# Fifteen expert tiles moved into the routing steps of a perceiver block with sixteen experts

## The chip, the cores and the metric

The kernel runs on one core of a Trainium2 chip. The metric is the time of one execution on the device in microseconds (us). The engines are TensorE (PE; its weight loads are listed apart as PEld), VectorE (DVE), ScalarE (ACT), GpSimd (POOL) and SyncE (SP, which here only issues DMAs). Each engine runs its own instructions in order; semaphores connect them.

## The reference

Input x has 128 sequences of 32 tokens, 256 wide: 4096 tokens. Three layers follow one another: a cross-attention over 257 context rows, a self-attention block with a small "qubit" feed-forward, and a mixture of experts. The change concerns the third and the end of the second:

```
c  = layernorm(x)                               # 4096 tokens x 256
scores = sigmoid(c @ gate_w.T)                  # 16 experts
combine = scores of the best 8 of (scores + expert_bias), divided by their sum, x 2.826
y  = sum over e of combine[:, e] * ((silu(c @ w_gate[e].T) * (c @ w_up[e].T)) @ w_down[e].T)
y += (silu(c @ shared_gate_w.T) * (c @ shared_up_w.T)) @ shared_down_w.T
out = x + y
```

Every token goes through all 16 experts and through the shared one, which the kernel treats as expert 0 with weight 1, so there are 17 experts.

## The kernel before, in words

The program is a row of phases with a barrier between each two: `phase_attend` (cross-attention), `phase_blocks` (self-attention), `phase_qubits`, `phase_route`, `phase_experts`. In each phase every engine has one instruction stream, written out by hand as a loop over steps; the order inside a step is the order of the calls in that loop. The `s[...]` semaphores count finished results, and `wait_ge` makes an engine wait for a count.

`phase_route` (L1302) works on pairs of 128-token groups, 16 pairs (`N2`), in a loop of 19 steps (`N2 + LAST`). For pair i, PE transposes the qubit values (`turn_qubits`, L1424), ACT copies them (`qubits_out`, L1471), PE multiplies them into the feed-forward result (`feed`, L1432), DVE adds the residual and takes statistics (`feed_out`, `centre`), then ends the layer norm (`outer`, L1529) and takes the next one's statistics (`outer_statistics`). POOL makes the deviations. Two steps later ACT normalises (`normalise_last`, L1478), PE transposes c (`turn`, L1442), ACT copies it twice (`c_out`: `c_t`, L1485, and the high part `c_hi`, L1486), DVE makes the low part (`low`, L1544), PE forms the gate scores (`gates`, L1451), ACT applies Sigmoid (`scores`, L1492), and DVE and POOL choose the best eight (`choose`, `keep`, `combine`, L1571). The banks `ff_ps` and `c_ps` are double; six of PSUM's eight banks are used. `convert` (L1574) splits the weights of expert 0 into a high and a low part on DVE; the other expert loaded here, expert 1, is split in the next phase.

`phase_experts` (L1604) has 17 x 8 = 136 jobs, one for each expert and each tile of 512 tokens, expert by expert. Each job has two halves of the inner width. A half is six products of 512 columns into a gate bank and six into an up bank (`hidden`, L1657: high by high, low by high, high by low, two blocks of the contraction each), Silu on ACT (L1697), their product on DVE (`gated`, L1723), and its split into a high part on ACT (`high`, L1691) and a low part on DVE (`low`, L1730). `down` (L1672) is 24 products of 256 columns for the job before, and `add` (L1739) adds the four results to `y_all`, which is the buffer `q_all`, with the routing weight as factor. Gate, up and down banks are double. The weights of expert e+1 are split by DVE during tiles 2 to 4 of expert e (L1710, L1714), and SP loads an expert as soon as its raw buffer is free (L1636).

Of the kernel before, what the change touches and what calls it, by code (L numbers as in the profile page):

```python
# [31 lines left out]
TILES = NT // TILE  # L32
CHUNKS = TILE // P
# [1268 lines left out]
def phase_route(nc, t, w, x1_dram):  # L1302

    with ExitStack() as ctx:
# [31 lines left out]

        qe_ps = bank(pb, "qe_ps")
# [4 lines left out]
        raw_in = sem("raw_in_f")  # L1342
# [4 lines left out]
            "score_out", "select_out", "best_out", "struck_out", "chosen_out", "kept_out", "sum_out", "inv_out", "comb_out")}  # L1347

        N2 = G // 2
        LAST = 3  # L1350
        in_range = lambda i: 0 <= i < N2
# [3 lines left out]
        with nc.Block() as block:  # L1355
            @block.sync
            def _(sp):
                def load(i):
                    if i >= 3:
                        sp.wait_ge(s["x2_out"], 2 * (i - 2))  # L1360
                    sp.dma_start(x1[:, i % 3], x1_dram[tokens(i), :].rearrange("(j p) d -> p j d", p=P)).then_inc(x1_in[i % 3], 16)

                load(0)
                for e in range(2):
                    sp.dma_start(t["raw"][:, e], w["experts"][e:e + 1]).then_inc(raw_in, 16)
                for i in range(1, N2):
                    load(i)
                sp.wait_ge(raw_in, 32)
# [50 lines left out]
            def _(pe):  # L1419
# [7 lines left out]
                def feed(i):  # L1427
                    pe.wait_ge(s["qe_out"], i + 1)
                    if i >= 2:
                        pe.wait_ge(s["y_out"], i - 1)  # L1430
                    for j in range(2):
                        mm = nc.tensor.matmul(ff_ps[i % 2][:, D * j:D * (j + 1)], qe_t[:, i % 2, j, :], t["w_ff"][0:32, :], start=True, stop=True)  # L1432
                    mm.then_inc(s["ff_sum"], 1)

                def turn(i):
                    pe.wait_ge(s["c_out"], 2 * (i + 1))
                    if i >= 2:
                        pe.wait_ge(s["lo_out"], i - 1)
                        pe.wait_ge(s["c_t_out"], i - 1)
                    for k in range(KT):  # L1440
                        for j in range(2):
                            mm = nc.tensor.transpose(c_ps[i % 2][:, 2 * P * k + P * j:2 * P * k + P * (j + 1)], c[:, i % 2, j, P * k:P * (k + 1)], t["ident"][:])  # L1442
                    mm.then_inc(s["c_turned"], 1)
# [10 lines left out]

                turn_qubits(0)
                feed(0)
                for i in range(N2 + LAST):
                    if in_range(i - 2):
                        turn(i - 2)
                        gates(i - 2)  # L1460
                    if in_range(i + 1):
                        turn_qubits(i + 1)
                        feed(i + 1)

            @block.scalar
            def _(act):
# [14 lines left out]
                def c_out(i):  # L1481
                    act.wait_ge(s["c_turned"], i + 1)
                    if i >= 2:
                        act.wait_ge(s["gate_sum"], i - 1)
                    nc.scalar.copy(c_t[:, i % 2].rearrange("p k n -> p (k n)"), c_ps[i % 2][:]).then_inc(s["c_t_out"], 1)  # L1485
                    nc.scalar.copy(t["c_hi"][:, :, tokens(i)], c_ps[i % 2][:].rearrange("p (k n) -> p k n", k=KT)).then_inc(s["hi_out"], 1)  # L1486
# [6 lines left out]

                qubits_out(0)
                for i in range(N2 + LAST):
                    if in_range(i - 2):
                        normalise_last(i - 2)
                        c_out(i - 2)
                        scores(i - 2)
                    if in_range(i + 1):  # L1500
                        qubits_out(i + 1)

            @block.vector
            def _(dve):
                def feed_out(i):
                    dve.wait_ge(s["ff_sum"], i + 1)
                    nc.vector.tensor_tensor(y[:, i % 2].rearrange("p j d -> p (j d)"), ff_ps[i % 2][:], flat(t["q_all"][:, pair(i), :]), ALU.add)\
# [34 lines left out]
                def low(i):  # L1542
                    dve.wait_ge(s["hi_out"], i + 1)
                    nc.vector.tensor_tensor(t["c_lo"][:, :, tokens(i)], c_ps[i % 2][:].rearrange("p (k n) -> p k n", k=KT), t["c_hi"][:, :, tokens(i)].bitcast(F32), ALU.subtract)\  # L1544
# [29 lines left out]
                def convert(which):  # L1574
                    dve.wait_ge(raw_in, 32)
                    high, low_part = t["w_hi"][:, 0, which], t["w_lo"][:, 0, which]
                    nc.vector.tensor_copy(high, t["raw"][:, 0, which]).then_inc(s["w_hi_out"], 1)
                    dve.wait_ge(s["w_hi_out"], which + 1)
                    nc.vector.tensor_tensor(low_part, t["raw"][:, 0, which], high.bitcast(F32), ALU.subtract).then_inc(s["w_lo_out"], 1)

                dve.wait_ge(s["cleared"], 1)
                for i in range(N2 + LAST):
                    if in_range(i - 1):
# [9 lines left out]
                    if i == 0:  # L1593
                        convert(0)
                    if i == N2:
                        convert(1)
                        convert(2)
                    if in_range(i - 2):
                        low(i - 2)
                    if in_range(i - 3):  # L1600
                        combine(i - 3)


def phase_experts(nc, t, w, out):  # L1604


    with ExitStack() as ctx:
# [20 lines left out]
        JOBS = EXPERTS * TILES  # L1628

        with nc.Block() as block:  # L1630
            @block.sync
            def _(sp):
                for e in range(2, EXPERTS):
                    if e >= 3:
                        sp.wait_ge(s["w_lo_out"], 3 * (e - 2))
                    sp.dma_start(raw[:, e % 2], w["experts"][e:e + 1]).then_inc(w_in[e % 2], 16)  # L1636
                for tl in range(TILES):
                    j = NE * TILES + tl
# [6 lines left out]
            def _(pe):  # L1645
                def hidden(j, half):
                    e, tl, u = j // TILES, j % TILES, 2 * j + half
                    inner = slice(P * half, P * (half + 1))
                    span = slice(tl * TILE, (tl + 1) * TILE)
                    for which, ps, free, done in ((0, gate_ps, "silu_out", "gate_sum"), (1, up_ps, "h_out", "up_sum")):  # L1650
                        if e:
                            pe.wait_ge(s["w_lo_out"], 3 * (e - 1) + which + 1)
# [8 lines left out]
                def down(j):  # L1661

                    e = j // TILES
                    if e:
                        pe.wait_ge(s["w_lo_out"], 3 * e)
# [37 lines left out]
            def _(dve):  # L1703
                def convert(e, which):

                    if which == 0 and e >= 2:
                        dve.wait_ge(w_in[e % 2], 16 * (e // 2))
                    if e >= 2:
                        dve.wait_ge(s["y_sum"], 2 * TILES * (e - 1))
                    nc.vector.tensor_copy(w_hi[:, e % 2, which], raw[:, e % 2, which]).then_inc(s["w_hi_out"], 1)  # L1710

                def convert_rest(e, which):
                    dve.wait_ge(s["w_hi_out"], 3 * (e - 1) + which + 1)
# [18 lines left out]
                def add(j):  # L1732
                    e, tl = j // TILES, j % TILES
                    if e:
# [6 lines left out]

                for j in range(JOBS):
                    e, tl = j // TILES, j % TILES
# [6 lines left out]
                    low(2 * j)  # L1750
                    if 2 <= tl < 5 and e + 1 < EXPERTS:
# [131 lines left out]
```

## Time and profile before

| | us |
|---|---|
| median of 3 runs | 2055.7 |
| lowest and highest of them | 2047.47, 2063.12 |
| the profiled execution | 2053.32 |
| its span on the core | 2051.5 |
| PE busy | 1932.0 (94%) |
| DVE busy | 1279.3 (62%) |
| ACT busy | 775.6 (38%) |
| POOL busy | 336.1 (16%) |
| mean granted clock of PE | 0.953 |
| routing, from its first PE instruction to the experts' first | 777.1 to 893.9 |

All other views are of the one profiled execution. Its page gives the busy time of each engine, the granted clock of PE (PEclk: 1.00 is 2.4 GHz, 0.50 is 1.2 GHz) and the chain of work that ended last; the trace can be asked for single instructions in order of time, for busy time by stretches, and for who waited for whom. Times are from the start of the span. A row of the form "x6" stands for that many instructions merged; where it has a length, it is that of the whole group. An end of a PE instruction is modelled, so differences of starts are the safer reading.

### The profile page before, as it was taken

The numbers are of one execution on the slowest core, as the hardware profiler recorded it, in microseconds if no ns is written. First come the engines' busy times: TensorE is split into PE (matmuls) and PEld (weight loads), VectorE is DVE, ScalarE is ACT, GpSimd is POOL, SyncE is SP. The second block draws the span as 40 slices with busy tenths as digits, with TensorE's granted clock in tenths as the row PEclk, the third lists the DMA queues.
The fourth block names the chain that finished last, engine by engine and source line by source line (L and its number), as shares of the span: only waits on it lengthen the run. The fifth ranks groups of instructions, "written<-read, shape, count | busy, mean of one in ns | idle before, by whom it ended". The sixth has DMA issues, their size and how long they took to land.

```text
span 2051.5 us, 40761 instructions
## 1 busy us (share of the span) xinstructions
PE 1932.0 (94%) x15672; PEld 1503.8 (73%) x15672; DVE 1279.3 (62%) x3130; ACT 775.6 (38%) x1382; POOL 336.1 (16%) x617
## 2 busy tenths in 40 slices
PE   4899989889999986889999999999999999999998
PEld 2444444357777764568888888888888888888887
DVE  4877877726877867965555555555555555555554
ACT  2666666625555533432222222222222222222222
POOL 4555555211222213410000000000000000000000
PEclk9999999978999985579999999999999999999999
DMA  5554554110110102100000000000000000000002
GB/s 174 157 153 145 156 164 141 30 55 23 33 33 23 33 13 77 37 16 17 16 16 1 16 16 16 1 17 16 16 1 16 16 16 1 16 16 1 1 11 73
DMA packets 68367, 91.33 MB, mean 45 GB/s; under 512 B 10448, under 2 KB 44368, under 8 KB 67920
## 3 DMA queue, kind: packets, MB, share of 16 engines
q1 hardware_dynamic: 46672, 50.85, 8.4%
q10 hardware_dynamic: 21504, 37.88, 5.7%
q8 instruction: 126, 2.06, 0.4%
q14 instruction: 65, 0.53, 0.1%
HBM read 73.59 MB, written 14.73 MB: 43 GB/s over the span
## 4 chain that ended last, share of the span: by engine, by line
PE 56%; issue 0%; DVE 0%; DVEq 0%
PE y_ps L1672 19%; PE gate_ps L1657 19%; PE up_ps L1657 19%; DVE q_all L1739 0%; DVEq L1630 0%
## 5 line engine op out<-in xcount | busy, mean ns | idle before, releaser
L1697 ACT ACTIVATE silu<-gate_ps 128x512 f32<-128x512 f32 x272 | 162.4, 597 | 843.9 <-PE gate_ps L1657 843.9
L1723 DVE TENSOR_TENSOR h<-up_ps,silu 128x512 f32<-128x512 f32 x272 | 188.0, 691 | 452.2 <-PE up_ps L1657 452.2
L1672 PE MATMUL y_ps<-w_hi,h_hi 128*128 128x256 f32 x1088 | 307.6, 283 | 1.6 <-issue 1.6
L1672 PE MATMUL y_ps<-w_lo,h_hi 128*128 128x256 f32 x1088 | 307.4, 283 | 0.0
L1672 PE MATMUL y_ps<-w_hi,h_lo 128*128 128x256 f32 x1088 | 307.4, 282 | 0.0
L1739 DVE SCALAR_TENSOR_TENSOR q_all<-y_ps,comb_all,q_all 128x256 f32<-128x256 f32 x544 | 237.8, 478 | 73.1 <-PE y_ps L1672 72.2
L490 DVE TENSOR_REDUCE top<-s_ps 128x1 f32<-128x257 f32 x512 | 196.6, 414 | 74.9 <-PE s_ps L240 73.8
L1672 PEld LDWEIGHTS y_ps<-w_hi,h_hi 128*128 128x128 f32 x1088 | 207.7, 191 | 7.7 <-issue 1.8
L1672 PEld LDWEIGHTS y_ps<-w_lo,h_hi 128*128 128x128 f32 x1088 | 207.4, 191 | 6.7
L1672 PEld LDWEIGHTS y_ps<-w_hi,h_lo 128*128 128x128 f32 x1088 | 208.1, 191 | 0.0
L359 ACT ACTIVATE probs<-t_ps 128x512 f32<-128x512 f32 x256 | 153.7, 604 | 83.2 <-PE t_ps L249 78.0
L1730 DVE TENSOR_TENSOR h_lo<-h,h_hi 128x512 fp32r<-128x512 f32 x272 | 185.1, 681 | 0.0
L1657 PE MATMUL gate_ps<-c_hi,w_hi 128*128 128x512 f32 x544 | 170.4, 394 | 3.2 <-PEq L54 3.2
L1657 PE MATMUL gate_ps<-c_hi,w_lo 128*128 128x512 f32 x544 | 172.0, 398 | 0.0
L1657 PE MATMUL gate_ps<-c_lo,w_hi 128*128 128x512 f32 x544 | 171.7, 397 | 0.0
L1657 PE MATMUL up_ps<-c_lo,w_hi 128*128 128x512 f32 x544 | 171.5, 397 | 0.0
L1657 PE MATMUL up_ps<-c_hi,w_lo 128*128 128x512 f32 x544 | 171.0, 396 | 0.0
L1657 PE MATMUL up_ps<-c_hi,w_hi 128*128 128x512 f32 x544 | 169.4, 392 | 0.0
L1691 ACT CAST h_hi<-h 128x512 fp32r<-128x512 f32 x272 | 166.2, 611 | 1.0 <-DVE h L1723 1.0
L240 PEld LDWEIGHTS s_ps<-k_stack,q_stack 128*128 128x128 bf16 x512 | 41.7, 98 | 117.4 <-DVE top L490 85.0
L240 PE MATMUL s_ps<-k_stack,q_stack 128*128 128x257 bf16 x512 | 111.9, 280 | 14.8 <-DVE top L490 9.2
L1657 PEld LDWEIGHTS gate_ps<-c_lo,w_hi 128*128 128x128 f32 x544 | 103.1, 189 | 24.6
(224 smaller groups left out, 3065.0 us busy)
## 6 DMA issues: line engine op xcount, KB each, us to landing
ctx_sb<-in_ctx_t ACTq DMA_DIRECT2D x32, 1028.0 KB, 6.6
raw<-in_experts SPq DMA_DIRECT2D x17, 768.0 KB, 4.2
parts_scratch<-kv_parts SPq DMA_DIRECT2D x96, 64.5 KB
k_stack<-parts_scratch SPq DMA_DIRECT2D x64, 96.8 KB
x_sb<-in_x ACTq DMA_DIRECT2D x32, 128.0 KB, 2.8
x_c<-in_x SPq DMA_DIRECT2D x16, 256.0 KB, 2.9
x_scratch<-x_b SPq DMA_DIRECT2D x16, 256.0 KB, 2.2
x_f<-x_scratch SPq DMA_DIRECT2D x16, 256.0 KB, 2.6
```

The lines of the kernel that those rows point to most:

```text
L240: nc.tensor.matmul(s_ps[:, n % SB, 0:KEYS], q_stack[:, g % QR, b, 4 * blk:4 * blk + 4, :].rearrange("p h t -> p (h t)"), k_stack[:, g % KR ...
L359: nc.scalar.activation(probs[:, g % 2, b, c, :], t_ps[:, n % 2, :], ACT.Exp).then_inc(s["exp_out"], 1)
L490: nc.vector.tensor_reduce(top[:, b, blk:blk + 1], s_ps[:, n % SB, 0:KEYS], AX, ALU.max).then_inc(s["top_out"], 1)
L1657: mm = nc.tensor.matmul(ps[u % 2][:], wp[:, e % 2, which, k, inner], t[cp][:, k, span], start=(i == 0), stop=(i == len(terms) - 1))
L1672: mm = nc.tensor.matmul(y_ps[j % 2][:, c, :], hp[:, 2 * (j % 2) + half, P * c:P * (c + 1)], wp[:, e % 2, 2, half, :], start=(i == 0), stop ...
L1691: nc.scalar.copy(h_hi[:, u % 4], h[:, u % 2]).then_inc(s["hi_out"], 1)
L1697: nc.scalar.activation(silu[:, u % 2], gate_ps[u % 2][:], ACT.Silu).then_inc(s["silu_out"], 1)
L1723: nc.vector.tensor_tensor(h[:, u % 2], up_ps[u % 2][:], silu[:, u % 2], ALU.mult).then_inc(s["h_out"], 1)
L1730: nc.vector.tensor_tensor(h_lo[:, u % 4], h[:, u % 2], h_hi[:, u % 4].bitcast(F32), ALU.subtract).then_inc(s["lo_out"], 1)
L1739: nc.vector.scalar_tensor_tensor(t["y_all"][:, g, :], y_ps[j % 2][:, c, :], t["comb_all"][:, g, e:e + 1], t["y_all"][:, g, :], ALU.mult, A ...
```

## The change

In `phase_route`, steps 4 to 18 each take one expert job, n = step - 4. Job n is expert n % 2 on tile n // 2, so the fifteen jobs are tiles 0 to 7 of expert 0 and tiles 0 to 6 of expert 1. A job's gate and up groups and the Silu, the product, the split and the adds that follow are put between the instructions of the routing step on PE, ACT and DVE; its `hidden` waits for `silu_out` (gate bank) or `h_out` (up bank) of the half before and has the same products as L1657; its `down`, with those of L1672, comes in the next step and its adds in the one after. To have banks for this, `ff_ps` and `c_ps` become single, and one bank each is taken for gate and up and two for down: all eight are in use. Expert 0 and 1 are both split in steps 0 to 3, the high parts on ACT, the low parts on DVE. SP loads experts 2 and 3 after pair 6. On DVE `low` moves ahead of `outer_statistics`; on PE `turn_qubits` moves ahead of `gates` and `feed` behind them; on ACT `scores` moves behind `qubits_out`. `phase_experts` does the other 121 jobs, begins with the last tile of expert 1 and splits expert 2 at its start.

```diff
+EARLY_JOBS = 2 * TILES - 1
...
-        ff_ps = [bank(pb, f"ff_ps{p}") for p in range(2)]
-        c_ps = [bank(pb, f"c_ps{p}") for p in range(2)]
+        ff_ps = bank(pb, "ff_ps")
+        c_ps = bank(pb, "c_ps")
         gate_ps = bank(pb, "gate_ps")
+        hidden_gate_ps = bank(pb, "hidden_gate_ps")
+        hidden_up_ps = bank(pb, "hidden_up_ps")
+        down_ps = pb("down_ps", [P, CHUNKS, D], F32)
...
+        AHEAD = 4
+        is_job = lambda n: 0 <= n < EARLY_JOBS
...
@@ phase_route, SP @@
                 for i in range(1, N2):
                     load(i)
+                    if i == 6:
+                        sp.wait_ge(s["w_lo_out"], 6)
+                        sp.dma_start(t["raw"][:, 0], w["experts"][2:3]).then_inc(next_in, 16)
+                        sp.dma_start(t["raw"][:, 1], w["experts"][3:4]).then_inc(next_in, 16)
...
@@ phase_route, PE @@
                 def feed(i):
                     pe.wait_ge(s["qe_out"], i + 1)
-                    if i >= 2:
-                        pe.wait_ge(s["y_out"], i - 1)
+                    if i:
+                        pe.wait_ge(s["y_out"], i)
                 def turn(i):
                     pe.wait_ge(s["c_out"], 2 * (i + 1))
-                    if i >= 2:
-                        pe.wait_ge(s["lo_out"], i - 1)
-                        pe.wait_ge(s["c_t_out"], i - 1)
+                    if i:
+                        pe.wait_ge(s["lo_out"], i)
+                        pe.wait_ge(s["c_t_out"], i)
+                def hidden(u, which, ps, free, done):
+                    n, half = u // 2, u % 2
+                    e, tl = n % 2, n // 2
+                    pe.wait_ge(s["w_lo_out"], 3 * e + which + 1)
+                    pe.wait_ge(s["lo_out"], 2 * tl + 2)
+                    if u:
+                        pe.wait_ge(s[free], u)
...
+                def down(n):
+                    pe.wait_ge(s["h_lo_out"], 2 * n + 2)
+                    if n:
+                        pe.wait_ge(s["added"], CHUNKS * n)
...
                 for i in range(N2 + LAST):
+                    n = i - AHEAD
+                    if is_job(n):
+                        hidden_gate(2 * n)
                     if in_range(i - 2):
                         turn(i - 2)
-                        gates(i - 2)
+                    if is_job(n):
+                        hidden_up(2 * n)
                     if in_range(i + 1):
                         turn_qubits(i + 1)
+                    if in_range(i - 2):
+                        gates(i - 2)
+                    if is_job(n):
+                        hidden_gate(2 * n + 1)
+                    if in_range(i + 1):
                         feed(i + 1)
+                    if is_job(n):
+                        hidden_up(2 * n + 1)
+                    if is_job(n - 1):
+                        down(n - 1)
+                down(EARLY_JOBS - 1)
...
@@ phase_route, ACT @@
+                def gate_silu(u):
+                    act.wait_ge(s["hidden_gate_sum"], u + 1)
+                    if u >= 2:
+                        act.wait_ge(s["h_out"], u - 1)
+                def high(u):
+                    act.wait_ge(s["h_out"], u + 1)
                 for i in range(N2 + LAST):
                     if in_range(i - 2):
                         normalise_last(i - 2)
+                    if is_job(n):
+                        gate_silu(2 * n)
+                    if in_range(i - 2):
                         c_out(i - 2)
-                        scores(i - 2)
                     if in_range(i + 1):
                         qubits_out(i + 1)
+                    if in_range(i - 2):
+                        scores(i - 2)
+                    if is_job(n):
+                        high(2 * n)
+                        gate_silu(2 * n + 1)
+                        high(2 * n + 1)
+                    if i < 3:
+                        convert_high(2 * i // 3, 2 * i % 3)
+                        convert_high((2 * i + 1) // 3, (2 * i + 1) % 3)
...
@@ phase_route, DVE @@
                 for i in range(N2 + LAST):
                     if in_range(i - 1):
                         outer(i - 1)
                     if in_range(i):
                         feed_out(i)
+                    if is_job(n - 2):
+                        add(n - 2)
+                    if is_job(n):
+                        gated(2 * n)
+                    if in_range(i - 2):
+                        low(i - 2)
                     if in_range(i - 1):
                         outer_statistics(i - 1)
+                    if is_job(n):
+                        hidden_low(2 * n)
                     if in_range(i - 3):
                         choose(i - 3)
                     if in_range(i):
                         centre(i)
-                    if i == 0:
-                        convert(0)
-                    if i == N2:
-                        convert(1)
-                        convert(2)
-                    if in_range(i - 2):
-                        low(i - 2)
+                    if is_job(n):
+                        gated(2 * n + 1)
                     if in_range(i - 3):
                         combine(i - 3)
+                    if is_job(n):
+                        hidden_low(2 * n + 1)
+                    if 1 <= i < 4:
+                        convert_low((2 * i - 2) // 3, (2 * i - 2) % 3)
+                        convert_low((2 * i - 1) // 3, (2 * i - 1) % 3)
+                add(EARLY_JOBS - 2)
+                add(EARLY_JOBS - 1)
...
@@ phase_experts @@
-        JOBS = EXPERTS * TILES
+        JOBS = EXPERTS * TILES - EARLY_JOBS
+        expert = lambda j: 1 + (j + TILES - 1) // TILES
+        tile = lambda j: (j + TILES - 1) % TILES
...
@@ phase_experts, DVE @@
+                for which in range(2):
+                    convert(2, which)
+                    convert_rest(2, which)
                 for j in range(JOBS):
                     gated(2 * j)
                     if j:
                         low(2 * j - 1)
+                    if j == 0:
+                        convert(2, 2)
...
```

## Rows read from the trace of the kernel before

**Rows 1.** chain of waits, 893 to 985 us: start, length, engine, product.

```profile
893.93 2.90 PE gate_ps L1657 x6
896.83 1.53 PE up_ps L1657 x6
898.36 1.39 PE gate_ps L1657 x6
...
906.73 2.87 PE y_ps L1672 x24
...
982.81 2.87 PE y_ps L1672 x24
```

**Rows 2.** busy time by windows: window, length, engines (instructions), PEclk, DMA share, GB/s.

```profile
820.00:840.00 20.00, 16.62 (x57) 11.45 (x57) 18.10 (x90) 8.07 (x18) 8.56 (x25) 0.50 0.14 41
1000.00:1100.00 100.00, 100.00 (x570) 87.53 (x569) 54.77 (x103) 25.62 (x47) 0.00 (x0) 1.00 0.05 17
```

**Rows 3.** timeline, PE, self-attention stage at full clock: start, length, engine, line, product, count.

```profile
715.67 1.99 PE L769 MATMUL vt_q_ps<-a_t,wq_self_c 128*128 128x256 f32 x8
717.50 1.89 PE L748 MATMUL x_k_ps<-w_concat_c,an_t 128*128 128x256 f32 x8
...
724.34 0.66 PE L756 MATMUL turn_ps<-ident,a 128*128 128x128 f32 x4
724.83 0.60 PE L880 MATMUL vt_q_ps<-ident,q_all 128*128 128x128 f32 x4
...
729.35 1.04 PE L890 MATMUL u_qm_ps<-w_m,v_t 128*128 128x8 f32 x8
730.25 1.97 PE L761 MATMUL x_k_ps<-a_t,wk_self_c 128*128 128x256 f32 x8
```

**Rows 4.** page, costliest groups: the job's work on ACT and DVE.

```profile
L1697 ACT ACTIVATE silu<-gate_ps 128x512 f32<-128x512 f32 x272 | 162.4, 597 | 843.9 <-PE gate_ps L1657 843.9
L1723 DVE TENSOR_TENSOR h<-up_ps,silu 128x512 f32<-128x512 f32 x272 | 188.0, 691 | 452.2 <-PE up_ps L1657 452.2
...
L1739 DVE SCALAR_TENSOR_TENSOR q_all<-y_ps,comb_all,q_all 128x256 f32<-128x256 f32 x544 | 237.8, 478 | 73.1 <-PE y_ps L1672 72.2
...
L1730 DVE TENSOR_TENSOR h_lo<-h,h_hi 128x512 fp32r<-128x512 f32 x272 | 185.1, 681 | 0.0
...
L1691 ACT CAST h_hi<-h 128x512 fp32r<-128x512 f32 x272 | 166.2, 611 | 1.0 <-DVE h L1723 1.0
```

**Rows 5.** timeline, DVE, one routing step; in brackets the idle time before.

```profile
836.00 0.88 DVE L1529 SCALAR_TENSOR_TENSOR q_all<-yn,rstd_f,x_f 128x256 f32<-128x256 f32 x2
...
842.56 0.88 DVE L1529 SCALAR_TENSOR_TENSOR q_all<-yn,rstd_f,x_f 128x256 f32<-128x256 f32 x2
843.80 0.69 DVE L1507 TENSOR_TENSOR y_f<-ff_ps,q_all 128x512 f32<-128x512 f32 x1 [0.36 <-PE ff_ps L1432]
```

**Rows 6.** timeline, ACT: table loads, self-attention stage and start of the experts.

```profile
712.29 1.28 ACT L996 ACT_TABLE_LOAD   x1
713.58 0.23 ACT L996 ACTIVATE root<-n 128x32 f32<-128x32 f32 x1
...
893.90 1.28 ACT L1697 ACT_TABLE_LOAD   x1 [2.92 <-PEq L54]
```

**Rows 7.** timeline, first routing steps, DVE and PE.

```profile
783.76 0.43 DVE L1577 CAST w_hi<-raw 128x512 fp32r<-128x512 f32 x1 [0.70 <-DMA raw<-in_experts]
...
804.34 1.11 PE L1442 MATMUL c_ps<-ident,c 128*128 128x128 f32 x4
```

**Rows 8.** timeline, DVE: routing's last instruction.

```profile
893.02 0.19 DVE L1571 SCALAR_TENSOR_TENSOR comb_all<-kept,inv_f 128x32 f32<-128x32 f32 x1
```

**Rows 9.** busy time by windows, self-attention stage, and a PE row inside the first.

```profile
460.00:480.00 20.00, 19.73 (x210) 16.69 (x212) 10.88 (x25) 9.36 (x15) 3.40 (x4) 0.76 0.09 27
540.00:560.00 20.00, 19.52 (x369) 15.62 (x369) 15.86 (x37) 11.65 (x20) 6.19 (x7) 1.00 0.10 29
...
472.47 2.46 PE L718 MATMUL u_qm_ps<-wm_c,w_t_c 128*128 128x8 f32 x16
```

More of the change, by code:

```diff
@@ L1506, in feed_out @@
                     dve.wait_ge(s["ff_sum"], i + 1)
-                    nc.vector.tensor_tensor(y[:, i % 2].rearrange("p j d -> p (j d)"), ff_ps[i % 2][:], flat(t["q_all"][:, pair(i), :]), ALU.add)\
+                    nc.vector.tensor_tensor(y[:, i % 2].rearrange("p j d -> p (j d)"), ff_ps[:], flat(t["q_all"][:, pair(i), :]), ALU.add)\
                         .then_inc(s["y_out"], 1)
@@ L1572, in combine, with convert_low @@
                                                    ALU.mult, ALU.mult).then_inc(s["comb_out"], 1)
[L1574 to L1579, printed above, removed]
+                def convert_low(e, which):
+                    dve.wait_ge(s["w_hi_out"], 3 * e + which + 1)
+                    nc.vector.tensor_tensor(t["w_lo"][:, e, which], t["raw"][:, e, which], t["w_hi"][:, e, which].bitcast(F32), ALU.subtract)\
+                        .then_inc(s["w_lo_out"], 1)
@@ new lines, in gated, with hidden_low @@
+                def gated(u):
+                    dve.wait_ge(s["hidden_up_sum"], u + 1)
+                    dve.wait_ge(s["silu_out"], u + 1)
+                    if u >= 2:
+                        dve.wait_ge(s["h_hi_out"], u - 1)
+                        dve.wait_ge(s["h_lo_out"], u - 1)
+                    nc.vector.tensor_tensor(h[:, u % 2], hidden_up_ps[:], silu[:, u % 2], ALU.mult).then_inc(s["h_out"], 1)
+                def hidden_low(u):
+                    n = u // 2
+                    dve.wait_ge(s["h_hi_out"], u + 1)
+                    if n >= 2:
+                        dve.wait_ge(s["down_sum"], 2 * (n - 1))
+                    nc.vector.tensor_tensor(h_lo[:, u % 4], h[:, u % 2], h_hi[:, u % 4].bitcast(F32), ALU.subtract).then_inc(s["h_lo_out"], 1)
@@ new lines, in add @@
+                def add(n):
+                    e, tl = n % 2, n // 2
+                    if e:
+                        dve.wait_ge(s["added"], CHUNKS * n)
+                        dve.wait_ge(s["comb_out"], 2 * tl + 2)
+                    for c in range(CHUNKS):
+                        g = CHUNKS * tl + c
+                        dve.wait_ge(s["down_sum"], 2 * n + 1 + c // 2)
+                        nc.vector.scalar_tensor_tensor(t["y_all"][:, g, :], down_ps[:, c, :], t["comb_all"][:, g, e:e + 1],
+                                                       t["y_all"][:, g, :], ALU.mult, ALU.add).then_inc(s["added"], 1)
@@ L1646, in hidden @@
                 def hidden(j, half):
-                    e, tl, u = j // TILES, j % TILES, 2 * j + half
+                    e, tl, u = expert(j), tile(j), 2 * j + half
                     inner = slice(P * half, P * (half + 1))
@@ L1732, in add @@
                 def add(j):
-                    e, tl = j // TILES, j % TILES
-                    if e:
+                    e, tl = expert(j), tile(j)
+                    if j >= TILES:
                         dve.wait_ge(s["y_out"], CHUNKS * (j - TILES + 1))
@@ L1750, in _ @@
                     low(2 * j)
+                    if j == 0:
+                        convert_rest(2, 2)
                     if 2 <= tl < 5 and e + 1 < EXPERTS:
```

79 lines of the change are left out of this document (56 added, 23 removed).

## The prediction

> **What bounds the kernel now.** The chain of waits was read first. From 893.9 us to the end it is TensorE (PE) and nothing else: one expert tile (a job) is 24 products of 512 columns (two groups of six into the gate bank, two into the up bank, 1.40 us a group) and 24 into the down bank (2.87 us), and from 906.73 to 982.81 us nine jobs pass, 8.454 us each [rows 1]. The busy table for 1000 to 1100 us says what this leaves: PE 100% busy at granted clock 1.00, VectorE (DVE) 55%, ScalarE (ACT) 26% [rows 2]. Ahead of it lies routing, from 777.1 to 893.9 us, 116.8 us long, where it is the other way round: in 820 to 840 us DVE is busy 18.10 of 20 us, PE sits at clock 0.50, the lower of its two levels (1.2 GHz), ACT is busy 8.07 us and GpSimd 8.56 us [rows 2]. A routing step lasts 6.56 us (L1529 at 836.00 and 842.56), and DVE idles 0.36 us in it [rows 5]. So routing is DVE's stage with PE nearly free, the experts are PE's stage with DVE half free, and the reader should see that the change lays 15 of the 136 jobs under routing.
>
> **What is removed.** The experts run 121 jobs instead of 136: 15 x 8.454 = 126.8 us off the chain [rows 1]. Their first two groups took 2.90 and 1.53 us instead of 1.40 each, since PE came from routing at clock 0.50; 1.6 us more goes if PE now arrives busy [rows 1]. Removed in sum: 128.4 us.
>
> **What a routing step becomes, PE.** The job's 8.45 us stay. The step's own products must be priced at the full clock, from the same shapes in the self-attention stage [rows 3]: the turn of c, four transposes, 0.49 us (724.34 to 724.83); the gates, eight narrow products, 0.90 us (729.35 to 730.25); feed, half of an eight-product group of 256 columns, 1.83/2 = 0.91 us (715.67 to 717.50); the qubits' two transposes no row shows at full clock: between nothing and another 0.49, I take half of a turn, 0.25, as they are half as many. Sum 2.55, so PE needs 11.0 us a step. At 1.2 GHz it would be twice that.
>
> **DVE.** Routing's part is 6.56 - 0.36 = 6.20 us [rows 5]. The job adds two gated products (0.691), two low parts (0.681) and four adds (0.478): 4.66 us [rows 4]. Sum 10.86. Two waits come in. hidden_low(2n+1) waits for ACT's high (0.61), which waits for gated(2n+1); combine covers some 0.5 of it, 0.1 to 0.2 shows. hidden_low(2n) waits for high(2n), which on ACT stands behind scores and a table load; laid out in order, with HG(2n) at 0 on PE: the turn ends at 1.9, the second group at 3.3, qubits and gates at 4.5; ACT does the two copies of c, the qubits' copy by 4.1, the load by 5.4, scores by 5.6, high by 6.3. DVE has gated(2n) at 3.5, then low and outer_statistics, and would be ready at 5.7. So between 0 and 0.6 us, less the later DVE comes. DVE: 11.0 to 11.6 us.
>
> **ACT.** 8.07 us in 20 us is 2.65 us a step [rows 2]. Added: two silu (0.597) and two high copies (0.611), 2.42 us [rows 4], and table loads. Silu behind Sigmoid needed a load of 1.28 us at 893.90 [rows 6]. In the new order Sigmoid stands between the two Silus of every step, so there are one or two loads a step, depending on whether Silu's table holds Sigmoid; I take two, as in the self-attention stage each change of function costs one every time, 2.57 us. Sum 7.6 us, under 11. In the row at 712.29 the next activation begins at 713.58, 0.01 us behind the load [rows 6]. The Trainium skill ("ScalarE: Activation LUTs", What ACT_TABLE_LOAD costs) asks some 1.38 us of drain more for each switch, 2.66 us in all; the trace does not show it here. By the skill's figure silu(2n+1) would end at 11.0 instead of 8.3, the next c would come about 1.1 us late to its turn, a step would be about 12.4 us and the sum 16 us higher than mine.
>
> **GpSimd** has 2.8 us of work a step and no more than now; its results are used a step later, so at 11 us a step it is further from the path than before. **SP's queue**: the loads of experts 2 and 3 stand behind pair 6's load and wait for the sixth w_lo, done by step 3; pair 7 is used at step 8, so their transfer has three steps of cover. Were the cover gone, step 8 would wait for 1.5 MB once, under 9 us. The single banks add waits on turn, feed and both hidden groups, but each is released by an instruction that now stands early in DVE's or ACT's order (y at the front, low ahead of the statistics); in the layout above none comes later than PE does. I take 11.3 us a step, between 11.0 (PE alone) and 12.6 (both DVE waits in full and another 1 us).
>
> **The start.** Before, PE's step 4 begins at 804.34 [rows 7]. DVE loses convert(0) with its wait in step 0 (0.70 + 0.43 + 0.69 = 1.8 us [rows 4, 7]) and gets six low parts in steps 1 to 3 (6 x 0.68 = 4.1 us); the six high copies go to ACT. PE gains: the qubits' transposes now stand ahead of the gates, so feed(3) no longer waits behind the first Sigmoid load. I put job 0's start at 802.5, between 801 and 806. Step 4 has no down group (-2.9) and begins at 1.2 GHz (+1.6 for the job, +0.3 for the rest): 10.3. Eleven full steps: 124.3. Steps 16 and 17 have neither feed nor qubits: 2 x 10.1. Step 18 is the job alone, 8.7. Last down 2.9; its last adds about 1.2; from the last DVE instruction to the experts' first product 0.7 (893.21 to 893.93) [rows 1, 8]. Together routing ends at 802.5 + 10.3 + 124.3 + 20.2 + 8.7 + 2.9 + 1.9 = 970.8 instead of 893.9: 76.9 us added. The conversion of expert 2 ahead of the first gated (2.2 us on DVE) lies under the first two groups (2.8 us).
>
> **Sum:** -128.4 + 76.9 = -51.5 us. The profiled execution took 2053.3 us, 2.4 under the median of the three runs: 2001.8, so about **2002 us**, 2.6% less. The three runs spread over 0.8%, so 1% is about what tells a change from none.
>
> **Rivals.** (A) The step becomes a loop of waits between PE, ACT and DVE, as single banks leave no slack and every tile crosses the three engines twice. For it: DVE and PE are within 0.3 us of each other, so any delay of one shows. Against: no wait in the layout stands on PE's path. At 13.0 us a step, 15 x 1.7 = 26 us more: 2028.
>
> (B) Slower: the clock. Everything above holds only at 2.4 GHz. For it: routing sits at 0.50 although PE counts as 83% busy [rows 2], and at 460 to 480 us the mean is 0.76 with PE 98.6% busy; it fell while PE ran 2.46 us of narrow products, eight columns each, on a weight load each [rows 9]. Routing's gates are of that kind. Against: they last 0.9 us here, between wide groups, and such mixes held 1.00 at 540 to 560 us [rows 9]. The point that decides: the gain is gone when a step takes 11.3 + 51.5/15 = 14.7 us, that is at a mean clock of 11.0/14.7 = 0.75. At 0.65 it is 16.9 us a step, +84 us: 2086; wholly at 0.50, 22 us a step, 2163. The Trainium skill speaks for this rival ("TensorE: Matmul & The Clock Gate", A second HAM failure mode: psum-queue depth-cycling): a kernel that goes round its accumulation banks idles for moments between groups so often that the clock keeps changing level; no row here shows it with wide groups.
>
> (C) The same through a clock of 0.76, as at 460 to 480 us: 14.5 us a step, 2050, within 1%.
>
> **Chances.** Forecast (11.0 to 12.6 us a step, 1995 to 2022) 0.80; A 0.10; C 0.05; B 0.05. Of A a tenth ends within 1% (over 2035). Faster by over 1% 0.89, within 1% 0.06, slower 0.05. The range takes in the forecast's bounds, the start's two ends and A: 1993 to 2028; C and B are left out.
>
> **What would show it.** Right: starts of L1529's successor some 11.3 us apart from step 5 on; PEclk 1.00 from about 805 us; PE near full in the routing windows; 32 table loads of 1.28 us or so; the experts' first product near 971 us at full clock, and 8.45 us a job from there. Wrong: a clock under 1.00 in steps 5 to 15 (B, C); PE idle time ended by silu or h (A); the experts beginning later than 985 us; a job in the experts dearer than before.

## The result, and the profile after

The changed kernel took 2003.3 us (median of 4 runs, 1998.7 to 2010.6) against 2058.8 us beside it: ratio 0.9745, 95% interval 0.9717 to 0.9772. Forecast were 2002 us and a ratio of 0.974. Run again with twenty-three runs of the kernel before beside it, it gave 0.9745 once more (0.9720 to 0.9771).

The profiled execution took 2010.6 us, the longest of the four. It entered routing at 784.27 us, the kernel before at 777.16; these 7.1 us arose ahead of anything that was changed. All lengths below are therefore counted from routing's first PE instruction (L1440, 784.27).

The busy table of the kernel after, by stretches of routing and one of the experts, answers to [rows 2] (window, length, busy time and instructions of PE, PEld, DVE, ACT, POOL, then PEclk, DMA share, GB/s):

```profile
800.00:820.00 20.00, 17.16 (x64) 13.12 (x64) 15.55 (x56) 12.05 (x23) 7.42 (x18) 0.60 0.26 95
840.00:860.00 20.00, 20.00 (x118) 16.61 (x117) 17.89 (x68) 12.92 (x22) 5.77 (x16) 1.00 0.10 28
1000.00:1100.00 100.00, 100.00 (x566) 87.32 (x565) 55.78 (x106) 26.57 (x48) 0.00 (x0) 1.00 0.05 17
```

Routing is now PE's stage: in 840 to 860 us PE is busy 20.00 of 20 us at clock 1.00, where it had 16.62 at 0.50, and from 834.65 to 970 us it never idles. DVE has 17.89 and ACT 12.92. Only the first steps, to about 815 us, are still run at 1.2 GHz.

One full step on PE, from the timeline (start, length, line, product):

```profile
868.29 0.62 PE L1480 MATMUL hidden_gate_ps<-c_hi,w_hi 128*128 128x512 f32 x2
...
869.67 0.60 PE L1458 MATMUL c_ps<-ident,c 128*128 128x128 f32 x4
870.03 0.71 PE L1480 MATMUL hidden_up_ps<-c_hi,w_hi 128*128 128x512 f32 x2
...
871.51 0.38 PE L1440 MATMUL qe_ps<-ident,qe_all 128*32 128x128 f32 x2
871.73 0.96 PE L1467 MATMUL gate_ps<-gate_f,c_t 128*128 128x16 f32 x8
872.54 0.71 PE L1480 MATMUL hidden_gate_ps<-c_hi,w_hi 128*128 128x512 f32 x2
...
874.12 1.12 PE L1448 MATMUL ff_ps<-w_ff,qe_t 32*128 32x256 f32 x4
875.17 0.74 PE L1480 MATMUL hidden_up_ps<-c_hi,w_hi 128*128 128x512 f32 x2
...
876.68 0.28 PE L1499 MATMUL down_ps<-w_hi,h_hi_f 128*128 128x256 f32 x1
...
879.50 0.62 PE L1480 MATMUL hidden_gate_ps<-c_hi,w_hi 128*128 128x512 f32 x2
```

From the first gate group at 868.29 to the next step's at 879.50 there are 11.21 us without an idle bracket: gate 1.38, turn 0.36, up 1.48, qubits 0.22, gates 0.81, gate 1.58, feed 1.05, up 1.51, down 2.82. The job alone is 8.77 of it, the rest 2.44.

The same step on ACT and on DVE:

```profile
872.31 1.28 ACT L1555 ACT_TABLE_LOAD   x1
873.60 0.20 ACT L1555 ACTIVATE score<-gate_ps 128x32 f32<-128x32 f32 x1
...
874.32 1.28 ACT L1565 ACT_TABLE_LOAD   x1
875.62 0.60 ACT L1565 ACTIVATE silu_f<-hidden_gate_ps 128x512 f32<-128x512 f32 x1
```

```profile
870.12 1.63 DVE L1694 SCALAR_TENSOR_TENSOR q_all<-down_ps,comb_all,q_all 128x256 f32<-128x256 f32 x4
871.71 0.69 DVE L1677 TENSOR_TENSOR h_f<-hidden_up_ps,silu_f 128x512 f32<-128x512 f32 x1
872.32 0.68 DVE L1636 TENSOR_TENSOR c_lo<-c_ps,c_hi 128x512 fp32r<-128x512 f32 x1
...
874.34 0.72 DVE L1684 TENSOR_TENSOR h_lo_f<-h_f,h_hi_f 128x512 fp32r<-128x512 f32 x1 [0.39 <-ACT h_hi_f L1572]
...
876.88 0.69 DVE L1677 TENSOR_TENSOR h_f<-hidden_up_ps,silu_f 128x512 f32<-128x512 f32 x1 [0.22 <-PE hidden_up_ps L1480]
```

ACT loads a table twice a step, 1.28 us each, and the next activation starts right at the load's end. DVE waits 0.39 us for ACT's high part and 0.22 us for PE's up group. Four adds take 1.62 us in a row.

The start and the end of routing, and the chain behind it, which answers to [rows 1] and [rows 7]:

```profile
811.76 1.22 PE L1480 MATMUL hidden_gate_ps<-c_hi,w_hi 128*128 128x512 f32 x2
```

```profile
977.13 0.88 DVE L1694 SCALAR_TENSOR_TENSOR q_all<-down_ps,comb_all,q_all 128x256 f32<-128x256 f32 x2 [0.48 <-PE down_ps L1499]
```

```profile
978.75 1.63 PE gate_ps L1786 x6
980.38 1.40 PE up_ps L1786 x6
981.78 1.40 PE gate_ps L1786 x6
```

Job 0 begins at 811.76, still at 1.2 GHz. Routing's last DVE instruction ends at 978.01, the experts' first product starts at 978.75, and its group takes 1.63 us where it took 2.90. Each later job takes 8.45 us as before (998.63 to 1007.08 in the chain).

| piece of routing, us | forecast | measured |
|---|---|---|
| routing's start to job 0 | 25.3 | 27.5 |
| step 4 | 10.3 | 10.4 |
| steps 5 to 15 | 124.3 | 123.0 |
| steps 16 and 17 | 20.2 | 19.3 |
| step 18, last down, adds, barrier | 13.5 | 14.3 |
| routing | 193.6 | 194.5 |
| added to the 116.8 of before | 76.9 | 77.7 |
| taken from the experts | 128.4 | 128.2 |

The 128.2 are fifteen jobs of 8.454 us and the 1.4 us that the experts' first two groups got shorter (4.43 to 3.03).

The line of steps 5 to 15 hides two misses. Step 5 took 12.48 us (822.17 to 834.65), since PE waited in it for ACT's c:

```profile
824.76 0.66 PE L1458 MATMUL c_ps<-ident,c 128*128 128x128 f32 x4 [1.05 <-ACT c L1541]
```

Step 15 took 9.63 us, as it has no feed and no qubits. Only the nine steps between them, 6 to 14, take 11.21 us each.

So -128.2 + 77.7 = -50.5 us by the two profiles, and -50.5 + 7.1 ahead of routing gives the 2053.3 to 2009.9 us that the two executions show within 0.7.

### The profile page after: what moved, and what is told of

Same layout as the page of the kernel before. It is cut to its first block, busy times and chain, and to the rows that moved or that the text cites. A ratio compares the mean times of both kernels' runs of the same rounds, so it can differ in the third digit from the quotient of the medians.

```text
span 2008.2 us, 40748 instructions
## 1 busy us (share of the span) xinstructions
PE 1893.5 (94%) x15622; PEld 1479.4 (74%) x15672; DVE 1277.9 (64%) x3124; ACT 815.8 (41%) x1416; POOL 340.7 (17%) x617
## 4 chain that ended last, share of the span: by engine, by line
PE 51%; issue 0%; DVE 0%; DVEq 0%
PE y_ps L1801 17%; PE gate_ps L1786 17%; PE up_ps L1786 17%; DVE q_all L1868 0%; DVEq L1760 0%
## 5 line engine op out<-in xcount | busy, mean ns | idle before, releaser
L1852 DVE TENSOR_TENSOR h<-up_ps,silu 128x512 f32<-128x512 f32 x242 | 167.5, 692 | 397.2 <-PE up_ps L1786 397.2
L1801 PE MATMUL y_ps<-w_hi,h_hi 128*128 128x256 f32 x968 | 273.6, 283 | 1.6 <-issue 1.6
L1801 PE MATMUL y_ps<-w_lo,h_hi 128*128 128x256 f32 x968 | 273.5, 283 | 0.0
L1801 PE MATMUL y_ps<-w_hi,h_lo 128*128 128x256 f32 x968 | 273.5, 282 | 0.0
L1868 DVE SCALAR_TENSOR_TENSOR q_all<-y_ps,comb_all,q_all 128x256 f32<-128x256 f32 x484 | 211.7, 479 | 65.4 <-PE y_ps L1801 64.6
L1801 PEld LDWEIGHTS y_ps<-w_hi,h_hi 128*128 128x128 f32 x968 | 184.8, 191 | 7.1 <-issue 1.8
L1801 PEld LDWEIGHTS y_ps<-w_lo,h_hi 128*128 128x128 f32 x968 | 184.5, 191 | 6.0
L1801 PEld LDWEIGHTS y_ps<-w_hi,h_lo 128*128 128x128 f32 x968 | 185.1, 191 | 0.0
L1859 DVE TENSOR_TENSOR h_lo<-h,h_hi 128x512 fp32r<-128x512 f32 x242 | 164.9, 681 | 0.0
L1786 PE MATMUL gate_ps<-c_lo,w_hi 128*128 128x512 f32 x484 | 152.3, 396 | 0.0
```

The lines of the kernel that those rows point to most:

```text
L1786: mm = nc.tensor.matmul(ps[u % 2][:], wp[:, e % 2, which, k, inner], t[cp][:, k, span], start=(i == 0), stop=(i == len(terms) - 1))
L1801: mm = nc.tensor.matmul(y_ps[j % 2][:, c, :], hp[:, 2 * (j % 2) + half, P * c:P * (c + 1)], wp[:, e % 2, 2, half, :], start=(i == 0), stop ...
L1852: nc.vector.tensor_tensor(h[:, u % 2], up_ps[u % 2][:], silu[:, u % 2], ALU.mult).then_inc(s["h_out"], 1)
L1859: nc.vector.tensor_tensor(h_lo[:, u % 4], h[:, u % 2], h_hi[:, u % 4].bitcast(F32), ALU.subtract).then_inc(s["lo_out"], 1)
L1868: nc.vector.scalar_tensor_tensor(t["y_all"][:, g, :], y_ps[j % 2][:, c, :], t["comb_all"][:, g, e:e + 1], t["y_all"][:, g, :], ALU.mult, A ...
```

## The experiments

The theory from the profile: a full step is PE's work and nothing else, and DVE's loop comes next, some 0.3 us behind (10.9 us). Rivals: a loop of waits through DVE and ACT sets the 11.21 us; or PE alone does and the others have much to spare. Then: the single banks cost nothing; the clock stays up only because every step has a job. Step lengths below are differences of the starts of the first gate group (of the turn of c where there are no jobs), read from one profile each; in the full steps from step 6 on they repeat to 0.02 us (0.04 in e_dve_plus3). e_gates_half was run last, when the 10.30 us of e_down_less were known; it stands first because it tests the main claim.

**e_same.** No edit.

> The changed kernel again, as the control for the runs beside it. Expected: 0.974 to 0.975 of the kernel before, a routing step of 11.2 us, routing (first PE instruction to the experts' first product) 194 to 195 us.

Measured: 2002.9 us (5 runs), routing 194.46 us, a step of 11.21. Routing began at 772.51 in it. The routing of two executions thus agrees within 0.02 us while what lies ahead differs by 11.8 us. These 11.8 us are the whole difference of the two (1999.1 and 2010.6 us), which is why the experiments are judged by the trace.

That routing agrees so closely is partly chance. Its first steps do not repeat like the later ones: in the five traces whose edits touch nothing before step 4 (the changed kernel, e_same, e_down_less, e_every_second, e_second_filled) job 0 begins 27.5, 27.5, 28.2, 26.7 and 27.5 us after routing's start. A difference of 1 us in job 0's start, or in routing's length, therefore tells nothing.

**e_gates_half: less work on PE.**

```diff
-                        for k in range(KT):
+                        for k in range(1):
                             mm = nc.tensor.matmul(gate_ps[:, NE * j:NE * (j + 1)], ...
```

> Leaves out half of the gate products (the second block of the contraction), 0.4 to 0.45 us of PE in each step, so the gate scores are others. Theory (PE sets the step at 11.21 us, the loop through DVE at 10.30): PE's saving comes off in full, a step of 10.75 to 10.85 us, PE busy throughout. Rival (a loop through ACT or DVE sets it): 11.2 us.

```profile
854.03 0.62 PE L1480 MATMUL hidden_gate_ps<-c_hi,w_hi 128*128 128x512 f32 x2
...
864.80 0.62 PE L1480 MATMUL hidden_gate_ps<-c_hi,w_hi 128*128 128x512 f32 x2
```

A step of 10.77 us, 0.44 less, the whole of what was taken: the gates take 0.37 us (857.47 to 857.84) instead of 0.81. PE stays busy 40.00 of 40 us (840 to 880). PE set the step.

**e_down_less: much less work on PE.**

```diff
-                        terms = [... for half in range(2) for hp, wp in ((h_hi, "w_hi"), (h_hi, "w_lo"), (h_lo, "w_hi"))]
+                        terms = [... for half in range(2) for hp, wp in ((h_hi, "w_hi"),)]
```

> Leaves out 16 of the 24 products of each down group inside routing (the low-part terms; the experts' phase is whole), 1.91 us of PE in each full step of 11.21. Theory (PE sets the step, and DVE's own loop, about 10.9 us with the hand-offs to ACT, is right behind it): a step of 10.7 to 11.0 us, PE idle 1.4 us or more in it. Rival 1 (PE alone, the other engines have the 10% to spare that their busy share shows): 9.3 to 10.2 us. Rival 2 (the step was DVE's all along): 11.2 us.

The timeline on PE and the busy table for 840 to 880 us:

```profile
860.20 0.62 PE L1480 MATMUL hidden_gate_ps<-c_hi,w_hi 128*128 128x512 f32 x2
...
862.52 0.66 PE L1458 MATMUL c_ps<-ident,c 128*128 128x128 f32 x4 [0.78 <-ACT c L1541]
...
870.50 0.62 PE L1480 MATMUL hidden_gate_ps<-c_hi,w_hi 128*128 128x512 f32 x2
```

```profile
840.00:880.00 40.00, 36.89 (x193) 28.28 (x193) 38.27 (x143) 30.04 (x48) 11.88 (x29) 1.00 0.09 28
```

Of 1.91 us only 0.91 came off: a step of 10.30 us, in which PE waits 0.78 us for c from ACT, and DVE is busy 38.27 of 40 us. This is the next bound, between what theory (10.7 to 11.0) and rival 1 (9.3 to 10.2) said: DVE's loop is 10.30 us, 0.9 us behind PE.

**e_dve_plus1 and e_dve_plus3: more work on DVE.**

```diff
+                    if is_job(n):
+                        for _r in range(1):      # 3 in the other
+                            nc.vector.tensor_tensor(idle[:, _r], nought[:], nought[:], ALU.subtract)
                     if in_range(i):
                         centre(i)
```

> Adds one idle 128x512 subtraction (about 0.6 us) to DVE in each step with a job, ahead of centre. Theory (DVE's loop is about 0.3 us behind PE): a step of 11.4 to 11.6 us. Rival 1 (DVE has 1 us to spare): 11.2 us. Rival 2 (DVE sets the step): 11.8 us.

> Adds three of these idle subtractions (about 1.8 us) to DVE in each step with a job. Theory: a step of 12.5 to 12.8 us (loop of 10.9 plus 1.8). Rival 1: 11.9 to 12.1. Rival 2: 13.0. [...]

```profile
L1721 DVE TENSOR_TENSOR idle_f<-nought_f 128x512 f32<-128x512 f32 x8 | 5.5, 684 | 0.0
```

```profile
855.02 0.62 PE L1482 MATMUL hidden_gate_ps<-c_hi,w_hi 128*128 128x512 f32 x2
...
866.23 0.62 PE L1482 MATMUL hidden_gate_ps<-c_hi,w_hi 128*128 128x512 f32 x2
```

```profile
855.78 0.62 PE L1482 MATMUL hidden_gate_ps<-c_hi,w_hi 128*128 128x512 f32 x2
...
867.92 0.62 PE L1482 MATMUL hidden_gate_ps<-c_hi,w_hi 128*128 128x512 f32 x2
```

One subtraction of 0.68 us changed nothing: 11.21 us. Three made it 12.16, that is 10.30 + 3 x 0.62. Both fit a DVE loop of 10.30 us and a PE bound of 11.21; the theory's 0.3 us of room was wrong, it is 0.9. The clock stayed at 1.00.

**e_no_tables: the two table loads away.**

```diff
-ACT.Sigmoid
+ACT.Tanh
```

> Sigmoid is replaced by Tanh in the gate scores, which computes other scores; if Silu's table holds Tanh, the two table loads of 1.28 us in each step go. Theory (the loads lie beside PE's work): ACT 2.6 us less busy a step, the step unchanged at 11.2 us, the kernel within 0.1% of the changed one. Rival (ACT's chain holds up hidden_low and gated): a step of 10.8 to 11.0 us. If the loads stay, nothing is told.

```profile
840.00:880.00 40.00, 40.00 (x235) 33.15 (x235) 35.27 (x131) 17.11 (x36) 12.03 (x30) 1.00 0.07 21
```

No load is left in the steps; ACT has 17.11 us in 40 instead of 26.41 in the changed kernel, and a step takes 11.22 us (858.21 to 869.43) as before. 2002.3 us. The loads cost nothing here.

**e_no_jobs: routing's new order and single banks, without the jobs.**

```diff
-EARLY_JOBS = 2 * TILES - 1
+EARLY_JOBS = 0
```

(and the experts' phase with all 136 jobs, expert 2 split during expert 1)

> The changed routing without any job: single banks, the new order and the splits on ACT and DVE stay, all 136 jobs run in the experts' phase. Theory (the single banks cost nothing, since each is released early in the order): a step of 6.2 to 6.6 us as before, routing 116 to 120 us, the kernel within 0.2% of the one before. Rival (single banks turn the step into a loop between PE, ACT and DVE): a step of 7 us or more, routing over 124 us, 0.4% or more slower than before.

Measured: ratio 1.0017 (0.9995 to 1.0040), routing 123.1 us instead of 116.8, a step of 6.72 us instead of 6.56. Neither bound was met: theory's 6.6 is exceeded, the rival's 7 not reached. The turn on PE now waits:

```profile
841.18 1.12 PE L1458 MATMUL c_ps<-ident,c 128*128 128x128 f32 x4 [1.04 <-ACT c L1540]
...
847.89 1.11 PE L1458 MATMUL c_ps<-ident,c 128*128 128x128 f32 x4 [1.03 <-ACT c L1540]
```

**e_single_old: the kernel before with single banks only.**

```diff
-        ff_ps = [bank(pb, f"ff_ps{p}") for p in range(2)]
-        c_ps = [bank(pb, f"c_ps{p}") for p in range(2)]
+        ff_ps = [bank(pb, "ff_ps")] * 2
+        c_ps = [bank(pb, "c_ps")] * 2
```

(and the waits for `y_out`, `lo_out` and `c_t_out` one step closer)

> The kernel before with single ff_ps and c_ps banks and the waits that belong to them, nothing else. Theory (the single banks are free in either order, and the 0.16 us a step that the changed routing costs without jobs is its order): a step of 6.56 us, routing 116.8 us. Rival (the single banks are what it costs): a step of 6.7 us or more.

Measured: a step of 6.56 us, routing 117.5 us (0.7 more), ratio 1.0015 (0.9997 to 1.0032):

```profile
833.11 1.11 PE L1442 MATMUL c_ps<-ident,c 128*128 128x128 f32 x4
...
839.67 1.11 PE L1442 MATMUL c_ps<-ident,c 128*128 128x128 f32 x4
```

The banks are free in the steps of the old order. That leaves the new order for the 0.16 us a step (the splits are done by step 3), and the wait in e_no_jobs is for ACT's c, not for a bank; the new order with double banks was not run, so this is argued and not shown. In steps with a job PE hides it.

**e_every_second: eight jobs, one in every second step.**

```diff
-EARLY_JOBS = 2 * TILES - 1
+EARLY_JOBS = TILES
...
+        job = lambda i: (i - AHEAD) // 2 if (i - AHEAD) % 2 == 0 else None
...
-                    e, tl = n % 2, n // 2
+                    e, tl = 0, n
```

> Only the eight tiles of expert 0 run in routing, one in every second step from step 4; the experts' phase does the other 128 jobs. Theory (a job costs in routing what it adds to the engine that sets the pace, here DVE): a pair of steps takes 2 x 6.2 + 4.7 = 17.1 to 17.7 us, routing about 160 us, the kernel 26 to 30 us (1.3 to 1.4%) faster than before, and 22 to 28 us slower than the changed one. Rival (with PE only three quarters busy the granted clock falls between the jobs): mean PEclk under 0.8 in the steps, a pair over 19 us, and a gain under 15 us.

Measured: ratio 0.9963 (0.9946 to 0.9980). Seven microseconds were gained, not the 26 to 30 of the theory. Routing is 177.4 us. The busy table and PE's timeline over a pair of steps:

```profile
840.00:860.00 20.00, 17.11 (x85) 13.81 (x84) 15.85 (x60) 12.33 (x19) 5.70 (x16) 0.84 0.09 27
```

```profile
845.75 0.62 PE L1481 MATMUL hidden_gate_ps<-c_hi,w_hi 128*128 128x512 f32 x2
...
856.73 0.66 PE L1459 MATMUL c_ps<-ident,c 128*128 128x128 f32 x4 [2.43 <-ACT c L1542]
...
858.07 1.56 PE L1468 MATMUL gate_ps<-gate_f,c_t 128*128 128x16 f32 x8 [0.46 <-ACT c_t L1549]
859.56 2.07 PE L1449 MATMUL ff_ps<-w_ff,qe_t 32*128 32x256 f32 x4
...
866.16 0.62 PE L1481 MATMUL hidden_gate_ps<-c_hi,w_hi 128*128 128x512 f32 x2
```

A pair takes 20.4 us (845.75 to 866.16). In its first step the gates' entry is 0.96 us long and feed's 1.12, as in the changed kernel. Then PE waits 2.43 us for c, and in the empty step the gates take 1.56 and feed 2.07: the clock has fallen to 1.2 GHz, and it stays there for most of the next down group (4.5 us for 841.22 to 845.75 instead of 2.87). PEclk is 0.84. The rival's mechanism is there, and two of its three bounds are met: over 19 us for a pair and a gain under 15 us, with a clock of 0.84, not under 0.8.

**e_second_filled: the same with idle products in the empty steps.**

```diff
+                def filler(m, count):
+                    pe.wait_ge(s["silu_out"], 2 * m + 2)
+                    for i in range(count):
+                        nc.tensor.matmul(hidden_gate_ps[:], t["w_hi"][:, 0, 0, i % 2, 0:P], t["c_hi"][:, i % 2, 0:TILE],
+                                         start=(i == 0), stop=(i == count - 1))
...
+                    if is_job(job(i - 1)):
+                        filler(job(i - 1), 8)       # and 4 more behind the gates
```

> The kernel with a job in every second step, plus idle products of 512 columns on PE in the steps without a job: eight at their start (1.86 us at full clock, where PE waited 2.4 us for c) and four behind the gates. They add PE work and nothing else. Theory (what that kernel lost, it lost to the clock, which fell in each empty step): PEclk 0.97 or more, a pair of steps 17.5 to 18.5 us instead of 20.4, routing 15 to 20 us shorter, the kernel near 0.987 of the one before. Rival (the pair is long by the waits between the engines, not by the clock): the pair stays at 20 us or grows with the 2.8 us added, to 21 to 23.

```profile
840.00:860.00 20.00, 18.97 (x105) 14.95 (x104) 17.55 (x69) 12.89 (x22) 6.44 (x18) 1.00 0.10 28
860.00:880.00 20.00, 18.39 (x102) 14.15 (x101) 17.57 (x69) 14.09 (x23) 6.30 (x16) 1.00 0.09 28
880.00:900.00 20.00, 19.54 (x94) 15.52 (x95) 15.10 (x62) 11.37 (x18) 5.71 (x16) 0.83 0.09 27
```

While the clock held 1.00 a pair took 18.3 us (850.58 to 868.89), with 2.8 us more on PE than those of 20.4. In 880 to 900 us it fell again (0.83), and that pair took 21.4 (868.89 to 890.29); the one behind it took 18.3 again. The kernel came to 0.9927 (0.9901 to 0.9954), routing to 172.35 us, 5 less and not 15 to 20. So the clock is shown to be 2 us of the shortfall of a pair. Over the four pairs of 20.4 us that would be some 8 us (an estimate, 4 x 2.1), about half of the 17 us by which e_every_second's routing (177.4) went past the theory's 160; what the rest is was not tried.

**v_spread: the weight splits moved out of the first steps.**

```diff
+        HIGHS = {0: (0,), 1: (1,), 3: (2, 3), 4: (4, 5)}
+        LOWS = {1: (0,), 2: (1,), 4: (2, 3, 4), 5: (5,)}
```

> The changed kernel with the six weight splits spread out: on ACT one high part each in steps 0 and 1 and two each in steps 3 and 4, on DVE one low part each in steps 1 and 2, three in step 4 (which has no adds yet) and one in step 5. Theory (the first steps are paced by DVE and by the chain statistics, POOL, normalise, turn, so every low part of 0.65 us taken out of steps 1 to 3 counts): job 0 begins 2 to 3.5 us earlier, at 24 to 25.5 us after routing's start instead of 27.5; the kernel 0.1 to 0.2% faster than the changed one. Rival (those steps wait for POOL and ACT anyway, DVE idled 1.4 and 2.2 us in them): under 0.7 us, no difference.

Measured: ratio 0.9769 (0.9744 to 0.9795), routing 197.9 us, 3.4 more. Job 0 began 26.7 us after routing's start, no earlier than in e_every_second, whose first steps are unchanged. Job 1 then waited for its split:

```profile
815.44 0.73 PE L1482 MATMUL hidden_gate_ps<-c_hi,w_hi 128*128 128x512 f32 x2 [3.36 <-DVE w_lo L1669]
```

The theory that each low part counts in the first steps fell: two fewer before step 3 and two fewer in it brought at most 0.8 us, not 2 to 3.5, and that is within what the start varies by itself. DVE idles 1.81 and 2.19 us in those steps for ACT's high part of c in this trace, so it had the room:

```profile
790.31 0.69 DVE L1637 TENSOR_TENSOR c_lo<-c_ps,c_hi 128x512 fp32r<-128x512 f32 x1 [1.81 <-ACT c_hi L1551]
...
797.96 0.69 DVE L1637 TENSOR_TENSOR c_lo<-c_ps,c_hi 128x512 fp32r<-128x512 f32 x1 [2.19 <-ACT c_hi L1551]
```

**v_warm: PE kept busy ahead of job 0.**

```diff
+                def warm(count):
+                    for i in range(count):
+                        nc.tensor.matmul(hidden_gate_ps[:], t["ident"][:], t["qe_all"][:, 0:16, :].rearrange("p g q -> p (g q)"), start=True, stop=True)
...
+                    warm({0: 0, 1: 0, 2: 2, 3: 3}.get(i, 0))
```

> The changed kernel with five idle fp32 products of 512 columns on PE in the first routing steps, two ahead of the first turn and three ahead of the second, where PE waited 3.4 and 2.6 us. Theory (the first steps are a chain through PE at 1.2 GHz, and job 0 begins cold): the clock rises before the second turn, job 0 begins 1 to 3 us earlier and lasts 1.6 us less, routing 190 to 192 us instead of 194.5, the kernel 0.1 to 0.2% faster than the changed one. Rival (the products come in the way of the chain at 1.7 us each while the clock is low): routing 195 to 198 us.

```profile
795.63 1.06 PE L1467 MATMUL gate_ps<-gate_f,c_t 128*128 128x16 f32 x8 [0.46 <-ACT c_t L1553]
...
797.68 4.54 PE L1506 MATMUL hidden_gate_ps<-qe_all,ident 128*128 128x512 f32 x6
...
805.38 0.72 PE L1480 MATMUL hidden_gate_ps<-c_hi,w_hi 128*128 128x512 f32 x2
```

The clock is up before step 2's gates (1.06 us instead of 1.89), job 0 begins at 25.5 us instead of 27.5 (26.7 to 28.2 in the five traces), and routing is 192.3 us, 2.1 shorter. The clock did not stay up, though: it was at 0.50 again from 798 to 801 us, in the three idle products, with PE busy all that time, and at 1.00 from 802. And job 0's step got no shorter (10.31 us, not 1.6 less than 10.41): PE waits 1.22 us in it for ACT's c. The kernel took 2001.0 us, ratio 0.9733 (0.9711 to 0.9756), against 0.9745 (0.9720 to 0.9771) of e_same: the gain of the trace is too small for the runs to show.

## Why the prediction was right

**PE sets the step.** Forecast 11.3 us (11.0 from PE's sum), measured 11.21. e_gates_half took 0.44 us off PE and 0.44 off the step. The prices from the full-clock rows of the self-attention stage [rows 3] held within 0.14 us each: turn 0.49 forecast, 0.36 measured; gates 0.90 and 0.81; feed 0.91 and 1.05; qubits 0.25 and 0.22. They sum to 2.55 and 2.44. The job itself grew from 8.45 to 8.77 us between other products, which I had not priced, so PE needs 0.21 us more than my 11.0. That the forecast is within 0.1 us is luck: I had put 0.3 us on top of PE's sum for waits, and in the steps from 6 to 14 there are none on PE.

**DVE close behind: mis-sized.** The term was 10.86 us of work and 11.0 to 11.6 with its waits. The loop is 10.30 (e_down_less), confirmed by 10.30 + 3 x 0.62 in e_dve_plus3. I had added mean durations, and instructions in a row overlap: four adds are 1.62 us, not 4 x 0.478 = 1.91, and `low` starts 0.61 us behind a `gated` of 0.69. It made rival A look nearer than it is: a step would have to grow by 0.9 us on DVE before it showed.

**ACT.** Two table loads a step, 1.28 us each, as forecast, with the next activation at their end (872.31 + 1.28 = 873.59 against 873.60). The drain of some 1.38 us for each switch, which the Trainium skill states ("ScalarE: Activation LUTs", What ACT_TABLE_LOAD costs), is not in the trace: the copy ahead of the first load ends at 872.29, the load begins at 872.31. With both loads gone the step stayed at 11.2 us.

**Single banks.** Free in the old order (e_single_old, 6.56 us a step). The new order with single banks and the early splits costs 6.3 us of routing when there are no jobs (e_no_jobs), a term that I had at zero; under PE's 11.21 us it is hidden.

**The first steps: wrong by 2.2 us.** I had job 0 at 25.3 us, it came at 27.5. Step 4 of the kernel before began at 27.2 us. To this I added 2.3 us net for the splits and took off 4.1 for the chain of feed(3), a gain that I never worked out; in the end the sum of both was 0.3 us more, not 1.8 less. v_spread shows no gain from fewer splits beyond what the start varies by itself, v_warm that some 2 us (1.2 at the least, against the earliest of the five traces) were PE at 1.2 GHz. e_gates_half fits this: it halves the gates in the first steps too, and job 0 began at 25.9 us. The table's other lines miss by 1.3 us at most, but in steps 5 to 15 by luck: step 5 took 1.2 us more than 11.3 for a wait that I did not have, and step 15, which I had counted as a full one, 1.7 less.

**The clock: the rival with the right mechanism.** In the changed kernel it stays at 1.00, as forecast. e_every_second shows B's mechanism: the clock falls once in every pair, in the gates (1.56 us, between the 1.07 at full clock and the 1.89 at 1.2 GHz), behind a wait of 2.4 us; whether the wait or the narrow products did it is not shown. Three quarters of the gain are lost (7 us instead of 26 to 30); of these some 20 us the clock accounts for some 8, by the estimate from e_second_filled. The Trainium skill's case of a clock that keeps changing level as PE idles between groups ("TensorE: Matmul & The Clock Gate", A second HAM failure mode: psum-queue depth-cycling) is not shown by any run here. In e_every_second the clock does change level in every pair, but around one long wait for ACT's c, not around moments between groups; in the changed kernel the single banks did not make PE idle. Why e_second_filled lost the clock again at 880 us, and v_warm in the middle of its idle products, stays open.

## What to carry to other kernels

When an engine is full in one stage and nearly free in the next, price the merged step by each engine's sum at the clock that the merged step will have, taken from rows at that clock, and look which sum is largest; the others need only stay under it with their waits. Lay enough under every step: half the jobs in every second step brought a seventh of the gain, in part because the clock fell in the steps between. Take an engine's loop from differences of starts, not from a sum of durations.

## What was unexpected of the hardware

- Idle products can pay: with 2.8 us more of them a pair of steps went from 20.4 to 18.3 us in three of four pairs, and five in front of job 0 shortened routing by 2.1 us.
- The same six products take longer between others of another shape: a gate group went from 1.40 to 1.58 us behind the gates, an up group to 1.51 behind feed. For both, the first pair of products is 0.71 to 0.74 us long in the timeline instead of 0.62.
- Of two executions of one kernel, the stages ahead of routing differed by 11.8 us (772.5 and 784.3), the full steps of routing by 0.01. The first four steps lie between: job 0 began 26.7 to 28.2 us after routing's start in five traces whose instructions up to there are the same.
